# Two reorderings in a decoder layer: the order of the first halves of the row tiles, and the place of one high split

## The edit

The four pieces of x are turned, copied and subtracted in the order first halves of both row tiles, then second halves, and TensorE waits for the first two pieces ahead of k-step 0 and for the other two ahead of k-step 4, instead of for all four. Apart from that, the high split of F.3 leaves slot 77 of the second attention and stands behind its timeline, directly before that of F.7.

```diff
@@ slots of the high splits
-            (3, 5, 11, 13, 19, 21, 23, 27, 29, 35, 37, 43, 45, 51, 53, 59, 61, 67, 69, 75, 77)]
+            (3, 5, 11, 13, 19, 21, 23, 27, 29, 35, 37, 43, 45, 51, 53, 59, 61, 67, 69, 75)]
-         dict(zip(HI_SLOTS[1], HI_ORDER[CHUNK["Q1.2"]:CHUNKS - 1]))]
+         dict(zip(HI_SLOTS[1], HI_ORDER[CHUNK["Q1.2"]:CHUNKS - 2]))]
@@ scalar
-            for tt in range(TT):
-                for half in range(2):
+            for half in range(2):
+                for tt in range(TT):
                     transposed_high("x", tt, half, ht)
...
             timeline(1)
-            split_hi(act, scalar_copy, CHUNK["F.7"])
+            for c in range(CHUNKS - 2, CHUNKS):
+                split_hi(act, scalar_copy, CHUNK[HI_ORDER[c]])
             rsqrt_guess(NORM["y"])
@@ vector
-                dve.wait_ge(tr_hi, (PHASES[phase] * TT + tt) * 2 + half + 1)
+                dve.wait_ge(tr_hi, half * TT + tt + 1 if phase == "x" else (PHASES[phase] * TT + tt) * 2 + half + 1)
...
-            for tt in range(TT):
-                for half in range(2):
+            for half in range(2):
+                for tt in range(TT):
                     transposed_low("x", tt, half, ht)
@@ tensor
-            for tt in range(TT):
-                transpose_in("x", tt)
+            for half in range(2):
+                for tt in range(TT):
+                    pe.wait_ge(xn_ready, tt + 1)
+                    transpose_half("x", tt, half)
...
             warm_up("x")
-            for tt in range(2 * TT):
-                wait_drained(pe, f"x{tt}")
             for i in range(K_CHUNKS):
                 for k in range(KT):
+                    if i == 0 and k % (KT // 2) == 0:
+                        for tt in range(TT):
+                            wait_drained(pe, f"x{2 * tt + k // (KT // 2)}")
                     project(f"K0.{i}", k, ht)
```

## The program it belongs to

```python
x = x + self_attention(layernorm(x))           # causal, rotary, 32 query heads, 8 key heads of 32
x = x + cross_attention(layernorm(x), ctx)     # with biases
x = x + ffn(layernorm(x))

def ffn(x, weight, weight_scale):
    xb = x.reshape(-1, K // 128, 128)
    s = max(abs(xb), axis=-1) / 448
    xq = fp8(xb / s)
    a = (xq * s).reshape(-1, K)
    return a @ (weight * scale_of_block).T
```

## The kernel as it stood

| | before |
|---|---|
| time, median of 3 runs | 252.94 us (252.92 to 252.97) |
| the profiled execution, its time | 253.18 us |
| its span on the slowest core | 251.4 us |
| PE busy | 234.7 us (93%) |
| POOL (GpSimd) busy | 150.8 us (60%) |
| DVE (VectorE) busy | 143.9 us (57%) |
| ACT (ScalarE) busy | 113.8 us (45%) |
| granted TensorE clock in every slice | 9 tenths or more |

### Its profile

How to read it: one execution, slowest core, us unless ns; L and a number is a source line. 1 busy time by engine, 2 the same in 40 slices (tenths; PEclk the granted TensorE clock), 3 DMA queues, 4 the chain that set the end, 5 groups by cost and what they waited for, 6 DMA issues and landing times.

```text
span 251.4 us, 6130 instructions; the slowest of 8 cores (250.0 to 251.4 us)
## 1 busy us (share of the span) xinstructions
PE 234.7 (93%) x2597; PEld 195.2 (78%) x2597; DVE 143.9 (57%) x291; ACT 113.8 (45%) x180; POOL 150.8 (60%) x82
## 2 busy tenths in 40 slices
PE   1989999999999989999999999999999999989994
PEld 1979988888778767678999887777876657868783
DVE  2646754567766762274734466665675237999332
ACT  2383522554665544505259545777664852010000
POOL 5099773347699632105269999888895996050500
PEclk9999999999999999999999999999999999999999
DMA  6999719842022200018960578122225110000022
GB/s 128 335 334 330 255 58 244 234 164 59 31 86 83 82 8 0 3 25 294 293 226 3 138 212 256 67 86 87 86 63 192 13 73 0 3 0 0 0 84 86
DMA packets 9119, 29.66 MB, mean 118 GB/s; under 512 B 1146, under 2 KB 1540, under 8 KB 9092
## 3 DMA queue, kind: packets, MB, share of 16 engines
q1 hardware_dynamic: 8496, 28.22, 37.4%
q10 hardware_dynamic: 596, 1.05, 1.2%
HBM read 28.22 MB, written 1.05 MB: 116 GB/s over the span
## 4 chain that ended last, share of the span: by engine, by line
PE 69%; DVE 11%; POOL 7%; ACT 6%; issue 4%; DMA 3%; POOLq 0%; ACTq 0%; DVEq 0%
PE acc L846 11%; PE acc L848 9%; PE acc L847 9%; PE acc L1022 8%; PE heads L962 6%; PE heads L1007 5%; PE acc L868 3%; PE heads L848 3%; PE heads L846 3%; PE heads L847 3%; DMA w_raw<-in_chunks 3%; DVE mx L773 3%; ACT probs_a L543 2%; POOL w_lo L363 2%; ACT probs_b L543 2%
## 5 line engine op out<-in xcount | busy, mean ns | idle before, releaser
L363 POOL TENSOR_TENSOR w_lo<-w_raw,w_hi 128x1024 fp32r<-128x1024 f32 x43 | 102.1, 2391 | 63.1 <-ACT w_hi L503 55.4
L503 ACT ACTIVATE w_hi<-w_raw 128x1024 fp32r<-128x1024 f32 x43 | 44.5, 1059 | 5.5 <-POOL w_raw L453 3.7
L846 PE MATMUL acc<-ht_hi,w_hi 128*128 128x256 f32 x144 | 43.3, 301 | 1.1 <-DVE ht_lo L661 1.0
L773 DVE TENSOR_REDUCE mx<-heads 128x4 fp32r<-128x1024 f32 (+1 forms) x32 | 33.5, 1088 | 17.5 <-PE heads L962 9.5
L847 PE MATMUL acc<-ht_hi,w_lo 128*128 128x256 f32 x144 | 40.6, 282 | 0.0
L848 PE MATMUL acc<-ht_lo,w_hi 128*128 128x256 f32 x144 | 40.6, 282 | 0.0
L846 PEld LDWEIGHTS acc<-ht_hi,w_hi 128*128 128x128 f32 x144 | 27.3, 190 | 5.6 <-issue 4.4
L847 PEld LDWEIGHTS acc<-ht_hi,w_lo 128*128 128x128 f32 x144 | 27.4, 191 | 0.2
L848 PEld LDWEIGHTS acc<-ht_lo,w_hi 128*128 128x128 f32 x144 | 27.4, 190 | 0.0
L543 ACT ACTIVATE probs_a<-heads 128x1024 f32<-128x1024 f32 (+1 forms) x16 | 13.8, 915 | 17.2 <-PE heads L1013 13.1
L543 ACT ACTIVATE probs_b<-heads 128x1024 f32<-128x1024 f32 (+1 forms) x16 | 13.8, 916 | 10.6 <-PE heads L1013 7.6
(11 more groups left out here) (213 smaller groups left out, 494.0 us busy)
## 6 DMA issues: line engine op xcount, KB each, us to landing
w_raw<-in_chunks SPq DMA_DIRECT2D x43, 512.0 KB, 5.9
xres<-in_x SPq DMA_DIRECT2D x4, 256.0 KB, 5.7
c_raw_lo<-in_ctx SPq DMA_DIRECT2D x2, 512.0 KB, 9.0
out_x<-xres ACTq DMA_DIRECT2D x4, 256.0 KB, 2.6
bo_sb<-in_bo SPq DMA_DIRECT2D x1, 512.0 KB, 8.6
c_raw_hi<-in_chunks SPq DMA_DIRECT2D x1, 512.0 KB, 7.8
c_raw_lo<-in_chunks SPq DMA_DIRECT2D x1, 512.0 KB, 8.5
h_raw_hi<-in_chunks SPq DMA_DIRECT2D x1, 512.0 KB, 7.3
```

The source lines that it names most:

```text
L363: tensor_tensor(lo, raw_place(c), hi.bitcast(FP32), ALU.subtract).then_inc(lo_split[PLACE[c]], 1)
L503: return nc.scalar.activation(dst, src, ACT.Copy)
L773: nc.vector.reduce_max(mx[n % 2][:, qt, :].rearrange("p (g d) -> p g d", d=HD)[:, :, 0], by_block_of_heads[:, :, qt, 0:nk], AX.X).then_inc ...
L846: high = nc.tensor.matmul(dst, left[0], right[0], start=first, stop=False)
```

## Forecast, written ahead of the run

TensorE was taken to bound most of the kernel, with both edits acting where it waits for another engine. The sum was 252.94 - 0.85 (start) - 1.0 (second attention's end) = 251.1 us, range 250.5 to 252.1.

## Timing with the edit

The kernel now needs 0.56% more time.

The kernel became slower, by a ratio of 1.0056 (95% interval 1.0038 to 1.0074). With the median of 252.97 us that the kernel before had in the same series, this is 252.97 x 1.0056 = 254.4 us; the median of the twelve executions compared is 254.2 us.

A forecast was written before the change was run, and what follows sets the result against it.

The forecast's parts named there:

- The start gains 0.85 us: First projection: products begin at about 15.55 us instead of 16.44, once two low splits are done; gain 0.85 us.
- The gain carries through: After the start: TensorE is nearly gapless and the transfer at 185.50 us moves along, keeping the 0.85 us.
- The end of the second attention gains 1.0 us: Second attention's end: denominator work starts 1.9 us earlier without ScalarE's 1.06 us split; TensorE can use 1.0 us.
- The moved split costs nothing: Behind the second attention: last splits and scaling end later, about 214.0 us; root wanted at 215.2 us, nothing given back.
- The way named for a slower end: Last chunk's GpSimd-ScalarE hand-over about 2.5 us longer, root late, start's gain swallowed by low splits: 253.6 us; slower 0.02.

## Afterwards

### Why the prediction was wrong

It forecast 251.1 us, faster; the kernel took about 254.4 us, slower by 0.56% (0.38 to 0.74%). The step that failed is the one that put the cost of the moved split at nothing.

**The main cause of the measured outcome is a wait of VectorE for GpSimd that the moved split brought about.** With F.3's high split behind the second attention, GpSimd's last three operations slide to 208.5 to 216.3 us, beside VectorE's chain that leads to the quantised rows and sets the end. There the subtraction of the mean takes 1.04 us instead of 0.75, and the scaling of 128 x 8 maxima 1.75 us instead of 0.17, together 1.87 us on every core. With only GpSimd's last subtraction left out, the latter fell back to 0.17 us. With GpSimd scaling F.7 ahead of its low part of F.3, its work ended some 3 us earlier and 1.1 us came back. With the split put back and the new start kept, the stretch from VectorE's residual sum to the quantising took 5.7 us again instead of 7.6 and the kernel 252.52 us, faster than before (ratio 0.9974, 0.9958 to 0.9990). The wait less the 0.9 us that the start gained makes 1.0 us of the 1.4 us measured; the rest fits the late transfers at the start, told below, though no run splits it off exactly.

Step by step:

- *The start gains 0.85 us.* Right in mechanism and size. The first product came 0.90 us earlier in the mean (16.41 to 15.51 us), and the second halves were ready in time.
- *The gain carries through.* Right behind 45 us, where the stretch from the first exponential to the last ones of the second attention kept its 154.0 to 154.1 us on nearly all cores. But between 15 and 23 us it failed on some cores. ScalarE splits the weight chunks 4 and 5 before it takes the first keys' high part, and their transfers keep their own time. In the trace of before chunk 5 was split by 19.8 to 21.2 us, ahead of the keys, rotated at 20.9 to 21.9, or level with them. With the keys nearly a microsecond earlier, four of eight cores lost time to it, one so much that TensorE idled 1.87 us and then ran for a while at the lower clock. The slowest core sets the time, so such a core costs its whole delay. The rows for it were there; only one core's were read, and in it the chunk was in time. With the keys' high part put ahead of chunk 5 the kernel took 1.0026 of the time before (1.0010 to 1.0042) instead of 1.0056, and only one core lost time there, 0.3 us.
- *The end of the second attention gains 1.0 us, as ScalarE's split no longer holds up the last units' denominators.* Mis-sized: 0.8 us on one core, nothing on seven. The 0.85 us that ScalarE waited for GpSimd were those of the slowest core, where the transfer of F.6 had come late (GpSimd idle 2.81 us for it, 0.32 us on core 0). On core 0 ScalarE began that split right behind the exponentials, and then waited 1.69 us for TensorE's sums of the last unit anyway. Without the split it waits 2.62 us. Nothing in the chain begins earlier, since the last unit's denominator starts 5.29 us after the exponentials in both. The chain of waits of one core had been taken for that of all. On a core with a late F.6 the move does help: with the split in its old place and GpSimd idle 2.3 to 2.8 us for F.6, three cores had 10.3 to 10.9 us from the last exponentials to the residual sum; with it moved, a core on which GpSimd waited 3.15 us had 10.1 us.
- *The moved split costs nothing.* This is the step that failed. It followed the semaphores alone: GpSimd's low split, scaling and low split would end late, but no one waits for them until the feed-forward products, and the root behind ScalarE's last split would be in time. All of that held: the root was done at 214.2 us and wanted at 216.6. What it left out is that two engines with no semaphore between them can still hold each other up: here VectorE lost 1.87 us beside GpSimd.
- *The way named for a slower end*, a late root, did not occur. The time came near it for another reason.

The Trainium skill states the mechanism, in "SBUF — State Buffer", section "SBUF: two separate sides": VectorE and GpSimd share one pair of ports as an exclusive lock for a whole instruction, which concerns VectorE's operations in a two-port mode or with two SBUF inputs, and the loser "fully blocks". The traces agree: 1.75 us with one input and 1.76 us with two, and in the change VectorE's operation ended within 0.04 us of GpSimd's on all cores. That other operations are left out fits too: the statistics kept 1.29 us beside GpSimd.

### What to carry to other kernels

When an edit delays an engine that nobody waits for, ask what will then run beside it. In this kernel GpSimd's work was cheap where VectorE read PSUM or idled, and dear beside VectorE's serial chain from SBUF. A busy time that grows by a factor of ten on a tiny operation may be a wait, although no view lists it as one: look at what ends with it. Before pricing a wait from a trace, read it on all cores: one that is there on the slowest core alone, or on none by a small margin, can be a transfer's luck. And moving a consumer earlier removes the margin by which transfers were in time, so look at what the in-order engine takes ahead of the new critical work.

### What the runs showed of the hardware

- A VectorE operation of 0.17 us held up by a GpSimd operation of 2.4 us counts as 1.75 us busy. The chain of waits gives it to VectorE.
- Not every operation of one kind waits: 128 x 8 and 128 x 1024 did, but a 128 x 1 operation of the same kind, issued beside GpSimd's scaling (212.09 us, after, core 0), took its 0.14 us. In "VectorE: DVE Perf Modes", section "Mode 2×_2P — use both read ports for one tensor", the Trainium skill says that the mode splits a tensor in halves; with one element there is nothing to split, which would fit this row, though no run here varied the size.
- After full-speed work and 1.87 us of idle time, TensorE resumed its products and then ran them for some 3 us at the lower clock; a core of another run did the same after 2.01 us of idle time. An idle stretch of 1.27 us, on one core of the kernel without F.7's low part, left the granted clock at 1.00 and cost 1.2 us, its own length.
- VectorE's subtraction of the mean, 0.75 us alone, took 1.04 us beside one GpSimd operation and 1.53 us beside another that ended later, and ended 0.54 to 0.56 us behind that operation each time.
- The residual sum, which reads PSUM and SBUF, ran beside GpSimd in 1.32 us for two; without GpSimd it takes 1.28 us (second row tile, before).
